# Second graph layer: the two per-token normalisations computed by ACT as factor and offset

## The diff under test

ACT computes x * rs + off instead, with off = -mean * rs, and DVE computes off for the four tiles of a group in one small operation. `flat_norm` stands on ACT between the exponential and the copy of the transposed probabilities, `head_xn` behind that copy. The two offset operations stand on DVE behind the soft maximum of group g and the row places (`vector_rows`) of group g-2. POOL waits for the offsets before it overwrites rs. ACT's loop has its first four steps written out, as DVE's has.

```diff
-        ve, rs = sb("ve", [128, 2, PG]), sb("rs", [128, 2, PG])
+        ve, rs, off = sb("ve", [128, 2, PG]), sb("rs", [128, 2, PG]), sb("off", [128, 2, PG])
...
             @block.scalar
             def _(act):
+                def head_xn(i):
+                    if not runs(i):
+                        return
+                    act.wait_ge(*off_ready[0].now(i))
+                    act.wait_ge(*pe_xT.before(i))
+                    act.sem_inc(act_gate.sem, 1)
+                    for p in range(PG):
+                        act.activation(xn[:, p, :], xt(i, p), ACT.Identity, bias=off[:, 0, p:p + 1],
+                                       scale=rs[:, 0, p:p + 1]).then_inc(xn_ready.sem, 1)
+
+                def flat_norm(i, b):
+                    if not runs(i):
+                        return
+                    act.wait_ge(*off_ready[1].now(i))
+                    act.wait_ge(*pe_fT.before(i))
+                    R.wait_landed(act, i - 2)
+                    act.sem_inc(act_gate.sem, 1)
+                    for p in range(PG):
+                        act.activation(flat[b][:, p, 0:C], xt(i, p), ACT.Identity, bias=off[:, 1, p:p + 1],
+                                       scale=rs[:, 1, p:p + 1]).then_inc(flat_ready.sem, 1)
...
                     low(g)
                     head(g + 1)
                     exp(g)
+                    flat_norm(g - 1, 1 - b)
                     probs_T(g)
+                    head_xn(g + 2)
                     flat_T(g - 1)
                     mixed_out(g)
                     head_h3(g + 1)
-                skewed(act, step)
+                skewed(act, step, first=4)
...
-                def head_xn(i):
+                def head_off(i):
                     if not runs(i):
                         return
                     dve.wait_ge(*rs_ready[0].now(i))
-                    dve.wait_ge(*pe_xT.before(i))
-                    for p in range(PG):
-                        dve.tensor_scalar(xn[:, p, :], xt(i, p), mv[:, 0, p, 0:1], rs[:, 0, p:p + 1],
-                                          ALU.subtract, ALU.mult).then_inc(xn_ready.sem, 1)
+                    dve.wait_ge(*xn_ready.before(i))
+                    dve.scalar_tensor_tensor(out=off[:, 0, :], in0=mv[:, 0, :, 0], scalar=-1.0, in1=rs[:, 0, :],
+                                             op0=ALU.mult, op1=ALU.mult).then_inc(off_ready[0].sem, 1)
...
-                def flat_norm(i, b):
+                def flat_off(i):
                     if not runs(i):
                         return
                     dve.wait_ge(*rs_ready[1].now(i))
-                    dve.wait_ge(*pe_fT.before(i))
-                    R.wait_landed(dve, i - 2)
-                    for p in range(PG):
-                        dve.tensor_scalar(flat[b][:, p, 0:C], xt(i, p), mv[:, 1, p, 0:1], rs[:, 1, p:p + 1],
-                                          ALU.subtract, ALU.mult).then_inc(flat_ready.sem, 1)
+                    dve.wait_ge(*flat_ready.before(i))
+                    dve.scalar_tensor_tensor(out=off[:, 1, :], in0=mv[:, 1, :, 0], scalar=-1.0, in1=rs[:, 1, :],
+                                             op0=ALU.mult, op1=ALU.mult).then_inc(off_ready[1].sem, 1)
...
                         R.vector_rows(dve, g - 2, bR)
-                    flat_norm(g - 1, 1 - b)
-                    head_xn(g + 2)
+                    head_off(g + 2)
+                    flat_off(g - 1)
                     head_x(g + 3, 1 - b)
                     norm(g)
                     head_stats(g + 3)
...
                     pool.wait_ge(*vs[0].now(i))
+                    pool.wait_ge(*off_ready[0].before(i))
                     pool.wait_ge(*xn_ready.before(i))
...
                     pool.wait_ge(*vs[1].now(i))
+                    pool.wait_ge(*off_ready[1].before(i))
                     pool.wait_ge(*flat_ready.before(i))
```

More of the change, by code:

```diff
@@ L1826, in phase_gnn1 @@
         flat_ready = sig("flat_ready", PG)
-        gate = sig("gate")
-        dve_signals = bn + part + vs + [xn_ready, e_steps, rc_ready, x3_ready, flat_ready]\
-            + R.dve_signals + M.dve_signals
+        off_ready = [sig("off0_ready"), sig("off1_ready")]
+        gate, act_gate = sig("gate"), sig("act_gate")
+        dve_signals = bn + part + vs + off_ready + [e_steps, rc_ready, x3_ready] + R.dve_signals + M.dve_signals
         xT_ready, h12_ready, p_ready, pt_ready, fT_ready = sig("xT_ready"), sig("h12_ready", 2), sig("p_ready", 2), sig("pt_ready"), sig("fT_ready")
         low_ready = sig("low_ready", 2)
-        act_signals = [xT_ready, h12_ready, h3_ready, low_ready, p_ready, pt_ready, o_ready, fT_ready] + R.act_signals
+        act_signals = [xn_ready, flat_ready, xT_ready, h12_ready, h3_ready, low_ready, p_ready, pt_ready, o_ready, fT_ready] + R.act_signals
         rs_ready = [sig("rs0_ready"), sig("rs1_ready")]
```

## The program it belongs to

```python
def _layernorm(x, axis=-1, eps=1e-05):
    m = jnp.mean(x, axis=axis, keepdims=True)
    v = jnp.var(x, axis=axis, keepdims=True)
    return (x - m) / jnp.sqrt(v + eps)

def _L1_gnn_ref(inp, adj, W1, W2, W3):
    h1 = jnp.einsum('bnc,cd->bnd', inp, W1)
    h2 = jnp.einsum('bnc,cd->bnd', inp, W2)
    h3 = jnp.einsum('bnc,cd->bnd', inp, W3)
    e = jnp.einsum('bnd,bmd->bnm', h1, h2)
    e = jax.nn.leaky_relu(e, ALPHA)
    e = jnp.where(adj[None, :, :] > 0, e, NEG_INF)
    attention = jax.nn.softmax(e, axis=-1)
    h_prime = jnp.einsum('bnm,bmd->bnd', attention, h3)
    return jax.nn.relu(h_prime)

x = x + _L0_gnn_ref(_layernorm(x, axis=-1), ...)
x = x + _L0_ffn_ref(_layernorm(x, axis=-1), ...)
x = x + _L1_gnn_ref(_layernorm(x, axis=-1), adj, ...)
x = x + _L1_ffn_ref(_layernorm(x, axis=-1), ...)   # routes each token to 2 of 8 experts
```

## Where the time went without the edit

| | us |
|---|---|
| median of 3 runs (lowest to highest) | 1695.62 (1692.04 to 1706.95) |
| the profiled execution, its own time | 1700.77 |
| its span in the profile | 1698.9 |
| PE busy | 1285.4 (76%) |
| DVE busy | 1017.9 (60%) |
| POOL busy | 813.5 (48%) |
| ACT busy | 737.0 (43%) |

### One profiled run, no edit

How to read it: one execution, slowest core, us unless ns; L and a number is a source line. 1 busy time by engine, 2 the same in 40 slices (tenths; PEclk the granted TensorE clock), 3 DMA queues, 4 the chain that set the end, 5 groups by cost and what they waited for, 6 DMA issues and landing times. The chain is left out here.

```text
span 1698.9 us, 34925 instructions
## 1 busy us (share of the span) xinstructions
PE 1285.4 (76%) x8909; PEld 1088.8 (64%) x8909; DVE 1017.9 (60%) x3818; ACT 737.0 (43%) x1710; POOL 813.5 (48%) x839
## 2 busy tenths in 40 slices
PE   3988888846888885099999994767672499999920
PEld 2777677734777774088888882555551388888920
DVE  2688888856888885245555554888874222222235
ACT  2555555514666664044444441444340255555510
POOL 3255555561366666334444442467676144444420
PEclk9999999977998997599999997877785699999965
DMA  6200000000010011256665652122111567766647
GB/s 153 32 1 0 0 0 0 1 1 1 14 32 31 30 34 38 67 184 199 197 194 191 195 189 73 53 72 73 58 38 40 142 215 220 214 220 217 222 131 198
DMA packets 134763, 168.57 MB, mean 99 GB/s; under 512 B 17584, under 2 KB 105520, under 8 KB 134704
## 3 DMA queue, kind: packets, MB, share of 16 engines
q1 hardware_dynamic: 98224, 122.49, 24.5%
q0 software_dynamic: 17408, 35.95, 6.1%
q10 hardware_dynamic: 19072, 9.46, 2.0%
HBM read 123.47 MB, written 44.37 MB: 99 GB/s over the span
## 5 line engine op out<-in xcount | busy, mean ns | idle before, releaser
L1602 POOL DMA_INDIRECT rows<-m_yb,m_dsti x288 | 277.4, 963 | 360.2 <-DVE m_dsti L1734 311.6
L1627 PE MATMUL psum<-m_xT,m_w 128*128 128x256 f32 (+1 forms) x864 | 200.2, 381 | 1.3 <-ACT m_xT L1668 1.3
L964 POOL DMA_INDIRECT dispatch<-g_flat,g1r_pos x128 | 133.5, 1043 | 74.3 <-DVE g1r_pos L945 37.4
L1627 PEld LDWEIGHTS psum<-m_xT,m_w 128*128 128x128 f32 (+1 forms) x864 | 149.1, 179 | 28.9 <-ACT m_xT L1668 1.9
L964 POOL DMA_INDIRECT dispatch<-a_flat,a1r_pos x128 | 130.1, 1016 | 75.6 <-issue 37.6
L1701 DVE TENSOR_TENSOR m_yb<-psum,m_w 128x256 f32<-128x256 f32 x72 | 30.6, 425 | 217.8 <-PE psum L1642 217.8
L1683 ACT ACTIVATE m_sg<-psum,m_w 128x256 f32<-128x256 f32 x288 | 118.1, 472 | 90.5 <-PE psum L1632 89.4
L1632 PE MATMUL psum<-m_xT,m_w 128*128 128x256 f32 x576 | 139.8, 386 | 7.7 <-ACT m_xT L1666 7.7
L1642 PE MATMUL psum<-m_w,m_sg 128*128 128x128 f32 x1152 | 140.5, 275 | 0.6 <-DVE m_yb L1701 0.6
L1676 ACT ACTIVATE m_sg<-psum 128x256 f32<-128x256 f32 (+1 forms) x216 | 79.0, 382 | 142.6 <-PE psum L1627 98.3
L1717 DVE TENSOR_TENSOR m_hT<-psum,m_sg 128x256 f32<-128x256 f32 (+1 forms) x216 | 88.4, 422 | 83.8 <-ACT m_sg L1676 81.2
(11 more groups left out here) (250 smaller groups left out, 2967.0 us busy)
## 6 DMA issues: line engine op xcount, KB each, us to landing
m_w<-in_c_wall SPq DMA_DIRECT2D x72, 578.0 KB, 3.6
m_w<-in_c_wall SPq DMA_DIRECT2D x72, 533.0 KB, 3.4
m_xg<-dispatch SPq DMA_DIRECT2D x144, 130.0 KB, 3.5
g1c_y<-rows SPq DMA_DIRECT2D x32, 256.0 KB, 3.1
fin_y<-rows ACTq DMA_DIRECT2D x32, 256.0 KB, 3.7
rows<-m_yb,m_dsti POOLq DMA_INDIRECT x288, 3.0
out<-x SPq DMA_DIRECT2D x16, 256.0 KB, 3.1
dispatch<-nobody SPq DMA_DIRECT2D x24, 130.0 KB, 6.8
```

The source lines that it names most:

```text
L964: pool.indirect_dma_start(out=dest, out_offset=bass.IndirectOffsetOnAxis(ap=self.pos[:, k, p:p + 1], axis=0), in_=flat[:, p, :], in_offset ...
L1602: pool.indirect_dma_start(out=rows_out, out_offset=bass.IndirectOffsetOnAxis(ap=dsti[j][:, t:t + 1], axis=0), in_=yb[j][:, t, :], in_offse ...
L1627: i = pe.matmul(bank[0:cn, TILE * m:TILE * m + TILE], w[j][:, HID * m + c0:HID * m + c0 + cn], xT[j % 2][:, :], start=(m == 0), stop=True, ...
```

## Measured

| | before | changed |
|---|---|---|
| median of 11 runs, us (lowest to highest) | 1700.28 (1691.87 to 1706.95) | 1713.58 (1708.87 to 1718.55) |
| span of the profiled execution, us | 1698.9 | 1706.0 |
| DVE busy, us | 1017.9 | 989.7 |
| ACT busy, us | 737.0 | 786.9 |
| first to last soft maximum of the stage, us | 1059.55 to 1278.80: 219.25 | 1048.83 to 1285.48: 236.65 |

A forecast was written before the change was run, and what follows sets the result against it. The prediction took DVE's list and TensorE's mixing chain, ending together at the reciprocals, to bound the step. Nearly no DVE relief and 0.5 us for half the 16 steps, 4 us more, gave 1699 us, range 1684 to 1711.

The forecast's parts named there:

- DVE's relief: Second graph layer: 1.9 us less DVE work a step, at most 30 us; nearly none expected to arrive.
- the chain through ACT: Flat normalisation ready at 1163.7 instead of 1163.08, then transposes, mixing matmuls and reciprocals; the last two 0.5 us later.
- the direction: Whole kernel: 4 us more; chances 0.66 within 1%, 0.15 slower by over 1%.
- 0.5 us for half the 16 steps: 4 us more: Second graph layer: mixing and reciprocals 0.5 us later in half the 16 steps, 4 us more in all.
- The start on ACT: Flat normalisation on ACT starts behind the cast at 1161.83 + 0.17 and the two offsets, at about 1162.4.
- The four operations on ACT: Flat normalisation on ACT: four operations of 390 ns each, overlapping a little, about 1.3 us.
- The number of steps: Delay counted in half the 16 steps; about 0.5 us of slack in the chain where PE runs at full clock.
- the 0.55 us by which I had the flat transposes late: Flat transposes (L1940) on TensorE start at about 1163.7 instead of 1163.15.
- The other side that I named: Mixing matmuls do not hold the reciprocals; two thirds of DVE's 30 us arrive, 1676 us; no separate chance given.

## Review

### Why the prediction was right or wrong

The main cause: with the change the flat normalisation (`flat_norm`) ends 1.3 us later in a middle step (3.52 instead of 2.20 us behind the soft maximum), TensorE does its transposes ahead of the mixing, and the mixing, which releases DVE's reciprocals, ends 1.3 us later (6.83 instead of 5.52 us). The middle steps went from 15.4 to 15.8 us to 16.4 to 17.3 us, the stage from 219.25 to 236.65 us, and the kernel from 1700.28 to 1713.58 us. With the flat normalisation alone put back on DVE it took 1693.56 us against 1696.79 us of the kernel before beside it (ratio 1.000, 0.9969 to 1.0031); with the other normalisation alone put back 1710.5 us (1.0077, 1.0048 to 1.0106).

That DVE's relief would not arrive, since its list and the mixing ended at the same time, held. Between 1085 and 1280 us of the changed kernel DVE waits 34.6 us ahead of the reciprocals, where it waited 3.9 us. With only the other normalisation, that of group g+2 (`head_xn`), moved to ACT, DVE had 1 us less to do in a step and the time stayed the same within its interval. The relief arrived only once the mixing no longer stood behind the flat normalisation: with the mixing ahead of the flat transposes, and ACT's list ordered to fit, the same work took 1682.9 us (ratio 0.995, 0.9919 to 0.9981), with 206.36 us in the stage; the same order with both normalisations on DVE took 1700.06 us (1.0044, 1.0018 to 1.0069) with 226.64 us. Neither the move nor this order gains by itself, the two together do. The order alone left the reciprocals where DVE's own list ends, and it made TensorE wait 32.7 us in nine steps for ACT's copy of the flat transposes, which then stood behind the mixed output.

That the chain through ACT would be later held too, and so did the direction. The step that failed is the sum of that chain, "0.5 us for half the 16 steps: 4 us more". The measured 1713.58 us lies 14.6 us above the 1699 us forecast and above its upper bound of 1711 us. Some 5 us of these 14.6 have no mechanism: the forecast stood on the median of the three runs then known, 1695.62 us, and all eleven give 1700.28 us. From that base the same sum would have given 1704 us, and a range of the same width would have held the result. The other 10 us are the chain's: it cost three to four times the 4 us that I had counted (13.3 us by the medians, 17.4 us in the stage), since three of its terms were too small:

- The start on ACT. I had it at 1162.4, or 1.52 us behind the end of the soft maximum; it was 1.87 us. The first offset started 0.36 us behind the start of the cast, not 0.17 us, and from the end of the second offset to ACT's first operation there were another 0.30 us. With the flat offset moved ahead of the row places, ACT started at 0.92 us, and 13.0 of the 17.4 us came back (1703.96 us, ratio 1.0045, 1.0024 to 1.0067).
- The four operations on ACT. I took 390 ns each from an operation that reads a scale per token from memory and no bias, and 1.3 us for four. These read both, take 482 ns each and 1.65 us for four, where DVE took 1.12 us. The Trainium skill, "ScalarE: Activation LUTs", section "What ACT_TABLE_LOAD costs", gives 186 ns and 0.833 ns per element, 93 ns more for each operand of one value per partition, and 93 ns of overlap between neighbours. An estimate from these figures of the page gives 386 ns at 128 elements with one such operand and 479 ns with two, and 1.64 us for four of the latter. The traces agree with each: 390 ns, 482 ns and 1.65 us.
- The number of steps. I counted half of them, as the chain would have slack wherever TensorE runs at full clock. In nine steps between 1100 and 1235 us the eight mixing matmuls of a group had taken 1.13 to 1.36 us in three, 1.61 us in one and 1.9 us in five; with the change they took 1.8 to 1.93 us in all nine of a like stretch, and the granted clock of the stage went from 0.80 to 0.74. The slack that I counted on was not there, and every middle step paid: the average of eight went from 15.5 to 16.8 us. The clock's own part was not isolated. For the middle steps the start alone is enough: the moved offset brought the mixing's end forward by 0.95 us in the step looked at, with the mixing at 1.93 us on both sides, and the eight middle steps became 0.98 us shorter on average. Of the rest, 4.0 us came back in the last three steps, where the mixing was also faster (1.05 us, where it had taken 1.93 us in two of the three).

The first two add 0.35 + 0.35 = 0.7 us to the 0.55 us by which I had the flat transposes late, 1.25 us in all, where the traces show 1.3 us in the step looked at and 1.16 us on average over the stage (17.4 us over 15 steps). I had counted 0.5 us in 8 steps.

The other side that I named, 1676 us if the mixing did not hold the reciprocals, did not come in this kernel. The kernel with both normalisations on ACT and the mixing ahead of the flat transposes went that way, to 1682.9 us.

### What to carry to other kernels

When a step is closed by two lists that end together, relieving one buys next to nothing, and the place of the moved work decides: ask what the engine that receives it, and the engine behind that, do next in their order. Here the move cost time because a third engine had the moved result's consumer ahead of the one that closes the step. The same move with TensorE's and ACT's orders changed was the fastest kernel of the study, and a like order without the move was slower than before, as a reordered list also delays what now stands later in it. Price a moved operation by a row with the same operands, and add the handover on both sides of it, in the step looked at: 0.47 us from the cast's start to the second offset's, 0.30 us from its end to ACT, 0.05 us from ACT to TensorE.

### What the runs showed of the hardware

- An ACT operation on 128x128 f32 in SBUF takes 482 ns with scale and bias read per partition, 390 ns with the scale alone, and 302 ns with neither (the squares in the attention phase, whose sum is read out by an instruction of its own). DVE's subtract and multiply with two such operands takes 344 ns, and four follow one another in 1.12 us against ACT's 1.65 us.
- The function Identity among exponentials, copies and Relu brought no further table load: the stage has one, of 1.3 us, as before. The Trainium skill, "ScalarE: Activation LUTs", section "Table sets: the hidden batching unit", says that cheap functions such as identity lie in every set; the trace agrees.
- The eight mixing matmuls of a group take 1.93 us at a granted clock of 0.50 (1164.4 to 1166.4 us of the kernel before) and 1.13 us at 1.00 (1212.2 to 1213.3 us).
- The granted clock in 1100 to 1220 us fell as the steps grew, as long as the mixing stood behind the flat transposes: 0.83 at 15.3 us a step, 0.81 at 15.6, 0.77 at 15.9, 0.76 at 16.6, 0.72 at 16.9 (averages of seven steps in that stretch). With the mixing first it was 0.87 at 14.2 us and still 0.83 at 16.2 us, so the length of the step is not all of it.
